# Expert numbers of the second expert stage read in rows of four from a table, in place of one by one

**Trace summary.** How to read it: one execution, slowest core, us unless ns; L and a number is a source line. 1 busy time by engine, 2 the same in 40 slices (tenths; PEclk the granted TensorE clock), 3 DMA queues, 4 the chain that set the end, 5 groups by cost and what they waited for, 6 DMA issues and landing times.

```text
span 735.4 us, 17004 instructions
## 1 busy us (share of the span) xinstructions
PE 677.4 (92%) x4636; PEld 445.6 (61%) x4637; DVE 518.8 (71%) x1896; ACT 444.8 (60%) x1197; POOL 221.2 (30%) x365
## 2 busy tenths in 40 slices
PE   3899999998698999999999699999989999999996
PEld 1677777766455565665656366666665656656563
DVE  6586555558458798778787666666648788787885
ACT  2533343355345757667676687777857676766754
POOL 2617000057053017700000045555557782000000
PEclk9899999999799999999999999999999999999999
DMA  8961111112900001100000011111101100000011
GB/s 263 299 196 53 30 47 43 33 38 63 366 1 1 1 8 53 55 11 0 0 0 0 18 37 44 42 40 39 36 25 49 51 18 0 0 0 0 1 29 30
DMA packets 47566, 37.18 MB, mean 51 GB/s; under 512 B 4833, under 2 KB 41505, under 8 KB 47394
## 3 DMA queue, kind: packets, MB, share of 16 engines
q1 hardware_dynamic: 44450, 30.34, 13.8%
q0 software_dynamic: 3072, 6.30, 2.8%
HBM read 24.30 MB, written 12.32 MB: 50 GB/s over the span
## 4 chain that ended last, share of the span: by engine, by line
PE 66%; DVE 12%; ACT 8%; issue 7%; POOL 3%; DMA 2%; SPq 1%; DVEq 0%; ACTq 0%; POOLq 0%
PE bank L655 9%; PE bank L426 8%; PE bank L330 6%; PE bank L376 6%; PE bank L389 6%; PE bank L648 5%; PE bank L808 4%; PE bank L642 4%; PE bank L349 4%; PE bank L640 4%; PE bank L439 3%; ACT pr L496 3%; DVE prT L404 3%; PE bank L658 2%; POOL xn L1238 2%
## 5 line engine op out<-in xcount | busy, mean ns | idle before, releaser
L496 ACT ACTIVATE pr<-sm,nmax 128x128 f32<-128x128 f32 (+3 forms) x272 | 149.9, 553 | 121.3 <-DVE nmax L551 120.8
L551 DVE CUSTOM_DVE_ANT_0 sm<-bank,maskw 128x128 f32<-128x128 f32 (+3 forms) x272 | 122.5, 487 | 14.5 <-issue 11.6
L389 PE MATMUL bank<-ident,pr 128*128 128x128 f32 x680 | 109.2, 286 | 16.0 <-DVE prT L404 7.1
L389 PEld LDWEIGHTS bank<-ident,pr 128*128 128x128 f32 x680 | 74.4, 142 | 60.9 <-DVE nmax L551 34.1
L562 DVE TENSOR_SCALAR pr<-pr,rinv 128x128 f32<-128x128 f32 (+3 forms) x272 | 101.0, 411 | 5.1
L376 PE MATMUL bank<-kT,qT 64*64 64x128 f32 (+3 forms) x1024 | 100.2, 462 | 0.0
L655 PE MATMUL bank<-wreg,hT 128*128 (+1 forms) x624 | 83.1, 276 | 1.2 <-ACT ys L748 0.6
L655 PEld LDWEIGHTS bank<-wreg,hT 128*128 128x128 f32 x624 | 75.7, 192 | 1.8 <-issue 1.6
L426 PE MATMUL bank<-prT,vv 128*64 128x128 f32 (+3 forms) x512 | 76.0, 439 | 0.0
L648 PEld LDWEIGHTS bank<-ident,sm 128*128 128x128 f32 x312 | 35.2, 140 | 58.7 <-ACT sm L858 38.4
L426 PEld LDWEIGHTS bank<-prT,vv 128*64 128x64 f32 x512 | 35.3, 136 | 51.8 <-issue 47.3
(11 more groups left out here) (192 smaller groups left out, 1185.1 us busy)
## 6 DMA issues: line engine op xcount, KB each, us to landing
xs<-sorted SPq DMA_DIRECT2D x62, 64.0 KB, 1.7
made<-ys SPq DMA_DIRECT2D x62, 64.0 KB, 1.5
sorted<-zeros SPq DMA_DIRECT2D x1, 2560.0 KB, 15.4
wreg<-in_L_ffn_W_dram SPq DMA_DIRECT2D x1, 2048.0 KB, 9.5
wreg<-in_L_ffn_b_dram SPq DMA_DIRECT2D x1, 2048.0 KB, 13.9
wreg<-in_L_ffn_w_gate_dram SPq DMA_DIRECT2D x1, 1792.0 KB, 10.0
wreg<-in_L_ffn_w_up_dram SPq DMA_DIRECT2D x1, 1792.0 KB, 13.7
wreg<-in_L_ffn_w_down_dram SPq DMA_DIRECT2D x7, 256.0 KB, 6.5
```

The source lines that it names most:

```text
L389: mm = nc.tensor.transpose(bank[4 + g % 2][:, at:at + P], pr[:, par, h, q_off(qt) + kt * P:q_off(qt) + (kt + 1) * P], ident[:, :])
L496: nc.scalar.activation(pr[:, par, h, q_off(qt):q_off(qt) + n], sm[:, qt % 2, h, 0:n], ACT.Exp, bias=nmax[:, par, c:c + 1], scale=-1.0, acc ...
L551: nc.vector.tensor_tensor_reduce(sm[:, qt % 2, h, 0:n], scores_at(qt, h), maskw[:, T - n:T], A.scale, 3e38, ALU.add, ALU.min, nmax[:, par, ...
```

**Timings so far.**

- time, median of 3 runs: 736.06 us (734.51 to 737.45)
- span of the profiled execution: 735.4 us
- PE, DVE, ACT, POOL busy, of the span: 92%, 71%, 60%, 30%
- PE, DVE, ACT, POOL busy in 425 to 534 us, the middle of the stage: 106.86, 70.46, 86.37, 58.12 us of 109.00
- granted TensorE clock in 425 to 534 us: 1.00
- chain that ended last: PE, DVE, ACT, issue: 66%, 12%, 8%, 7%

**Computes.**

```python
logits = xt @ Wr + br
p = jax.nn.softmax(logits, axis=-1)
probs, idx = jax.lax.top_k(p, K)                       # K = 2 of E = 8 experts
probs = probs / probs.sum(axis=-1, keepdims=True)
h = jnp.einsum('td,edf->etf', xt, W1) + b1[:, None, :]   # D = 128, F = 512
h = _layernorm(jax.nn.relu(h), g1, be1)
y = jnp.einsum('etf,efd->etd', h, W2) + b2[:, None, :]
y = _layernorm(jax.nn.relu(y), g2, be2)
gate = (jax.nn.one_hot(idx, E, dtype=x.dtype) * probs[..., None]).sum(axis=1)
out = jnp.einsum('te,etd->td', gate, y)
```

**Patch.** A second table, `quads1`, holds the expert numbers once more, arranged in rows of four tiles for three uses: W1 of the tiles j+3 (UP), W2 of the tiles j-1 (OUT) and the bias of the tiles j+2 (BIAS), each shifted as its use asks. In one step of four, TensorE reads the eight numbers of its two uses, VectorE the four of its one and GpSimd four from the old table, and they hold them in registers for the four steps. TensorE's read stands behind the transposes of the hidden rows, VectorE's behind its statistics, where the reads of one number stood at the top of the step. The steps before tile 0 and behind tile 39 read one by one as before. Three more operations ahead of the stage fill the new table. The loop's body has its four steps as before.

```diff
--- before.py
+++ after.py
@@ -157,7 +157,9 @@
         last = sb("last", [P, E])
         base = sb("base", [P, E])
         over = sb("over", [P, TILES1, E])
-        expert_f = sb("expert_f", [P, TILES1])
+        expert_w = sb("expert_w", [P, TILES1 + 4])
+        expert_f = expert_w[:, 1:TILES1 + 1]
+        quads1 = sb("quads1", [P, TILES1 // 4, 3, 4], I32)
         expert0 = sb("expert0", [P, TILES0], I32)
         expert1 = sb("expert1", [P, TILES1], I32)
         pos_f = sb("pos_f", [P, 4, NT])
@@ -787,13 +789,31 @@
 
 
         def run1(eng, step, first, stop):
-            j = loops(eng, step, first, ((4, TILES1 - 4, 4, True),))
-            while j < stop:
-                step(j, j % 2, None)
+
+            def of(j, k, i=None):
+                step(j, k % 2, k % 4, j // 4 if i is None else i)
+
+            j = first
+            while j < 4:
+                of(j, j)
                 j += 1
+            with eng.Fori(1, TILES1 // 4 - 1) as i:
+                for k in range(4):
+                    of(4 * i + k, k, i)
+            for j in range(TILES1 - 4, stop):
+                of(j, j)
 
         def ok1(j):
             return in_range(j, TILES1)
+
+        UP, OUT, BIAS = range(3)
+
+        def quads(eng, i, first, count):
+
+            loaded = nc.values_load_multi_w_load_instructions(
+                quads1[0:1, bass.ds(i, 1), first:first + count, :].rearrange("p a w k -> p (a w k)"),
+                engines=[eng], min_val=0, max_val=E - 1)[1]
+            return {first + n: loaded[4 * n:4 * n + 4] for n in range(count)}
 
         def moe1_pe(pe):
             def rows(j, par):
@@ -812,12 +832,18 @@
                 pe_down(pe, M1, j, par, lambda c: w2_w[:, bass.ds(e, 1), c, :].rearrange("p a d -> p (a d)"),
                         shift_row[:, bass.ds(e, 1), :].rearrange("p a d -> p (a d)"))
 
-            def step(j, s, kind):
-
-                e_down = pe_expert(pe, expert1, j - 1, E - 1) if ok1(j - 1) else None
-                e_up = pe_expert(pe, expert1, j + 3, E - 1) if ok1(j + 3) else None
+            held = {}
+
+            def step(j, s, q, i):
+
                 if ok1(j):
                     pe_hidden(pe, M1, j, s)
+                    if q == 0:
+                        held.update(quads(PE_ENGINE, i, UP, 2))
+                    e_up, e_down = held[UP][q], held[OUT][q]
+                else:
+                    e_down = pe_expert(pe, expert1, j - 1, E - 1) if ok1(j - 1) else None
+                    e_up = pe_expert(pe, expert1, j + 3, E - 1) if ok1(j + 3) else None
                 if ok1(j + 4):
                     rows(j + 4, s)
                 if ok1(j - 1):
@@ -862,10 +888,12 @@
             return eng.value_load(expert1[0:1, bass.ds(j, 1)], min_val=0, max_val=E - 1)
 
         def moe1_dve(dve):
-            def step(j, s, kind):
+            held = {}
+
+            def step(j, s, q, i):
                 h, y = ok1(j + 1), ok1(j - 2)
-
-                e = expert_of(dve, j + 2) if ok1(j + 2) else None
+                if not ok1(j):
+                    e = expert_of(dve, j + 2) if ok1(j + 2) else None
                 if not isinstance(j, int) or -1 <= j < TILES1 + 2:
 
                     if h:
@@ -875,6 +903,10 @@
                         dve.wait_ge(M1.yr, j - 1)
                         i1 = nc.vector.bn_stats(hst[:, s, 1, :], yb[:, s, :])
                     i1.then_inc(M1.stat, 1)
+                    if ok1(j):
+                        if q == 0:
+                            held.update(quads(DVE_ENGINE, i, BIAS, 1))
+                        e = held[BIAS][q]
                     dve.wait_ge(M1.stat, j + 2)
                     if not isinstance(j, int) or j >= 4:
                         dve.wait_ge(M1.yn, j - 3)
@@ -901,9 +933,14 @@
             run1(dve, step, -3, TILES1 + 2)
 
         def moe1_pool(pool):
-            def step(j, s, kind):
-
-                e = expert_of(pool, j)
+            held = []
+
+            def step(j, s, q, i):
+
+                if q == 0:
+                    held[:] = nc.values_load_multi_w_load_instructions(
+                        expert1[0:1, bass.ts(i, 4)], engines=[POOL_ENGINE], min_val=0, max_val=E - 1)[1]
+                e = held[q]
                 pool.wait_ge(M1.rst, j + 4)
                 v = yb[:, s, :]
                 nc.gpsimd.tensor_tensor(v, v, hmv[:, s, 1, 0:1].broadcast_to([P, D]), ALU.subtract).then_inc(M1.ym, 1)
@@ -1122,6 +1159,10 @@
             link(dve, V.tensor_tensor(over[:, 0:tiles, 0:n], tile_f[:, 0:tiles, 0:n],
                                       last[:, 0:n].unsqueeze(1).broadcast_to([P, tiles, n]), ALU.is_ge))
             link(dve, V.tensor_reduce(expert_f[:, 0:tiles], over[:, 0:tiles, 0:n], AX.X, ALU.add))
+            if l == 1:
+                for w, at in ((UP, 4), (OUT, 0), (BIAS, 3)):
+                    V.tensor_scalar(quads1[:, :, w, :], expert_w[:, at:at + tiles].rearrange("p (a k) -> p a k", k=4),
+                                    float(n - 1), None, ALU.min)
             V.tensor_scalar((expert0, expert1)[l][:, :], expert_f[:, 0:tiles], float(n - 1), None, ALU.min).then_inc(L[l].table, 1)
 
 
@@ -1479,6 +1520,7 @@
             V = nc.vector
             V.memset(zeros[:, :], 0.0).then_inc(s_cd, 1)
             V.memset(eps[:, :], EPS)
+            V.memset(expert_w[:, :], 0.0)
             V.memset(ones_f[:, :], 1.0)
             V.memset(ones_b[:, :], 1.0)
             link(dve, V.memset(later[:, :, :], 1.0))
@@ -1572,6 +1614,7 @@
 CONST_ZERO = 1
 CONST_ALL = 2
 MIX_BEHIND = 2
+PE_ENGINE, DVE_ENGINE, POOL_ENGINE = mybir.EngineType.PE, mybir.EngineType.DVE, mybir.EngineType.Pool
 
 
 # ---- launch: one core; inputs and outputs as the reference has them ----
```

**Effect.** Change in run time: +5.8%.

The changed kernel takes 779.62 us (median, 777.81 to 780.03) against 736.36 us in the same comparison: a ratio of 1.058, 95% interval 1.055 to 1.061, 43 us slower. The profiled execution has a span of 778.0 us. In the experiments behind, the ratios leave out three slow executions (1,083 us of the kernel before, 1,192 and 3,573 us of the kernel with TensorE's and VectorE's reads put back), where all others of the same kernel lie within 6 us.

What follows compares the result with a forecast made beforehand. It took the second expert stage as bound by TensorE and ScalarE handing work over without slack. Loop gain and operations ahead of the stage summed as -0.6 + 0.4 = -0.2 us, giving 736.0 us, range 734.2 to 742.0.

Steps and rivals of the forecast that it cites:

- the step that failed: TensorE's read behind every fourth step's transposes: eight numbers stay near the free 0.49 us, leaving half of the 1.2 us gain.
- In an ordinary step these loads cost nothing: Second expert stage: two loads fit the 1.14 us behind the W1 product; transposes still start 0.05 us after ScalarE.
- TensorE is 0.15 us late where the loop turns over: One step in four, two loads before the wait cost some 0.15 us; removing them gains at most 1.2 us over eight rounds.
- I can't price a load by any row: On TensorE's read of eight numbers behind the transposes: no profile row was held to give a load's price.
- The forecast of no change: Whole kernel: the sum of -0.2 us counted as nothing, with a chance of 0.60 for within 0.5%.
- The eight numbers cost little more than one load: TensorE's read behind the transposes, ahead of the row transpose: held likeliest, staying near the 0.49 us there.
- The rival of eight loads in a row: Behind the transposes: 0.2 us each, 1.6 us, 9 us over eight rounds, 745 us; no own chance, slower by over 0.5% 0.28.
- VectorE and GpSimd wait longer than their loads should take: In each step of the second expert stage, both engines' waits were to exceed their loads; no size given.
- The three operations ahead of the stage: Three more small VectorE operations before the table's signal, for which TensorE's first transpose waits: 0.3 to 0.6 us more, once.

**Why the prediction was wrong.**

**The main cause, and the step that failed.** TensorE reads eight expert numbers in one block of 2.9 us, behind the transposes of the hidden rows, where the next work of TensorE is due 0.49 us later. The prediction put this at nothing: the eight numbers were to cost little more than one load and to stay near the 0.49 us. From these transposes to that of the next input rows (the row transpose) it took 3.3 us, once in each of the eight rounds of the loop and twice outside it, and TensorE's clock fell behind it. With TensorE's reads alone put back, the kernel took 742.94 us in place of 779.62, with VectorE's put back too 738.85 us, a ratio to the kernel before of 1.0014 (0.9992 to 1.0036). In one round of the loop (17.01 us after, 12.81 before, 4.20 more), by the starts in the timelines:

| | us a round |
|---|---|
| transposes to row transpose, 3.31 in place of 0.46 | +2.85 |
| lower clock behind the stall: 3.70 us from the row transpose to the next transposes, where it is 2.95 at a clock of 1.00 (in the kernel without the tests); the step behind it 3.72 in place of 3.14 | +1.33 |
| a restart behind a stall at full clock, 2.95 in place of 2.77 | +0.18 |
| no reads in front of the wait at the loop's turn, 3.14 in place of 3.30 | -0.16 |

The eight rounds together take 35.0 us more (137.49 in place of 102.46), the four steps from tile 0 on, with their read, 3.2 and those from tile 36 on 4.2: 42.5 us in all, with the clock they lose.

**"In an ordinary step these loads cost nothing" was right.** In the kernel before, TensorE is through with its two reads 0.4 us before ScalarE's hidden rows are ready (the reads end at 452.8, ScalarE at 453.18, and the transposes start 0.05 us after that). The same two reads moved behind the transposes (1.5 us of the sequencer's time) brought the kernel to 794.27 us, beside 735.43 for the kernel before (one run each): they weren't cheap, they were hidden. In the other direction, with the block of eight moved in front of the wait and VectorE's reads put back, it was 757.24 us (one run). TensorE's sequencer runs ahead of its array: the two reads start at 451.4, 0.7 us before the product with W1 that was issued ahead of them, so that what stands in front of the wait for ScalarE runs while the array is busy. Behind the wait this lead is gone: the block starts within 0.1 us of the transposes of 486.36, and TensorE has nothing but their 0.66 us to work on.

**That TensorE is 0.15 us late where the loop turns over, one step in four, with two reads and a branch in front of the wait, and that the change gives this back, was right.** The step at the turn went from 3.30 to 3.14 us. It is 1.2 us in eight rounds against 43.

**"I can't price a load by any row" was false, and it let the failed step stand.** The trace of the kernel before has the read under its own line, in the engine's queue: a load of 302 ns, a register operation of 151 ns and an assertion of 18 ns for each number. It isn't in the busy time, and the timeline doesn't show it, so it has to be asked for by line. From those rows eight numbers are at least 8 x 0.169 = 1.35 us of tests and one load of 0.30 or more, 1.65 us without any gap: three times the 0.49 us that are free. The forecast of no change was ruled out by rows that were there.

**"The eight numbers cost little more than one load" was near for the load and false for the read.** One load has 302 ns for one register, 333 for four and 594 for eight. The tests are not shared: with them gone on all three engines and all else as in the change, 3.31 us became 1.00, and the kernel took 741.18 us, 3 us over the 737.93 of the kernel before on its chip, in place of 43. The tests are therefore 2.3 of the 2.9 us, and with what hangs on them some 40 of the 43 us.

**The rival of eight loads in a row, with 745 us, had the right place and too small a price.** It gave 0.2 us a number, 1.6 us in all, as two reads were to fit into the 1.14 us between the product with W1 and the transposes. They don't: the two take 1.4 us (451.4 to 452.8) and start before the product. In the block of eight it was 0.36 us a number (2.9 / 8), and the stall of 2.85 us in place of 1.1 had a second price that the rival left out, the clock. The row of 491.50 to 493.37 us of the changed kernel shows a granted clock of 0.50 (1.2 GHz), 1.8 us behind the end of a stretch in which TensorE ran 0.66 us of 3.31; the two matmuls with W1 there took 2.07 us in place of 1.12. With two blocks of four a round, 1.9 us from the transposes to the row transpose, the clock stayed at 1.00 from 440 to 530 us and fell in two later rounds, so behind shorter stalls the fall was rarer and not ruled out. The Trainium skill, in "TensorE: Matmul & The Clock Gate", section "What's actually happening", says that the throttled clock is the default and activity releases it; this trace agrees, with the fall behind the long stall and the return to 1.00 within the next step.

**That VectorE and GpSimd wait longer than their loads should take was right for GpSimd, as far as can be measured, and wrong for VectorE.** VectorE's four numbers take 1.44 us of standing still between its statistics and their aggregation, and ScalarE, which takes its work in order, has the roots of those statistics in front of the copy that TensorE needs. Under TensorE's longer stall this is hidden; with TensorE's reads put back it costs 0.44 us a round, and the kernel is 0.75% slower than before (0.49 to 1.01%).

**The three operations ahead of the stage** were given 0.3 to 0.6 us. They can't be seen: the kernel that keeps them, with TensorE's and VectorE's reads put back, is level with the one before within an interval of -0.6 to +2.7 us, which is wider than the term.

**What to carry to other kernels.**

A number read from SBUF into a register has a price (0.7 us here when read alone, 0.36 in a block of eight) that sits in the engine's sequencer and in no busy share; ask the trace for the line of the read before judging where it may go. Fewer and larger reads do lower the sum (2.9 us for eight numbers here, against 1.5 us for two read one at a time), but a block has to fit into the slack of one place, and the many small ones had each a place in front of a wait for another engine. Where the values are known to be in range, leaving out the runtime tests takes off four fifths of the block (2.3 of 2.9 us here).

**What the runs showed of the hardware.**

- A load of registers from SBUF by TensorE's sequencer took 302 ns for one number, 333 for four and 594 for eight; VectorE's took 347 and GpSimd's 324 ns for four. The Trainium skill, in "Runtime: NRT & Kernel Launch", section "Instruction fetch mechanics", has about 200 ns a register, in bulk too, for the loads that the runtime injects. From SBUF these runs differ from that: 302 ns for a single register, and 74 ns a register with eight in one load.
- The test of one number took TensorE 146 + 18 ns, and 0.29 us with the gaps between the instructions.
- Behind a stretch of 3.3 us in which TensorE ran only its four transposes, the granted clock fell to 0.50 in the round shown, about 1.5 us after TensorE had started again, and the step behind took 3.6 to 3.8 us in place of 3.14 in every round. Behind stretches of 1.9 us (two blocks of four a round) it stayed at 1.00 from 440 to 530 us and fell in two rounds after that; behind pauses of 1.7 to 1.9 us (the block of eight in front of the wait) it fell three times of nine. What decides between these is not shown.
